# An attention cell on Trainium2: both units' scores from two row tiles of TensorE, and softmax sums from the exponential's accumulation

**Profiler page.** One profiled execution on the slowest core, in us unless ns is written; L12 is line 12 of the kernel. 1 busy time (PEld: TensorE's weight loads), 2 busy tenths in 40 slices (PEclk: granted clock), 3 DMA queues, 4 the chain that ended last, 5 costly groups with the idle time before them and its releaser, 6 DMA issues. The chain is left out here.

```text
span 699.5 us, 14459 instructions; the slowest of 8 cores (691.8 to 699.5 us)
## 1 busy us (share of the span) xinstructions
PE 617.6 (88%) x5125; PEld 373.7 (53%) x5125; DVE 462.5 (66%) x1366; ACT 392.7 (56%) x1005; POOL 139.2 (20%) x197
## 2 busy tenths in 40 slices
PE   5569999999998699999955899999999987996996
PEld 3324455555554466666631355556555545654875
DVE  4458878778783388888886777787777705554122
ACT  3403767677677377777730265666666653873341
POOL 3210101101011177677630010010000005400000
PEclk9856999999999899999975599999999996996999
DMA  5999478397596600000002113905900007000000
GB/s 133 160 200 122 79 137 113 91 113 161 135 122 124 76 3 1 1 2 1 2 1 70 27 43 98 119 5 129 119 2 1 3 1 217 24 2 0 1 1 12
DMA packets 32791, 46.37 MB, mean 66 GB/s; under 512 B 12350, under 2 KB 19654, under 8 KB 32720
## 3 DMA queue, kind: packets, MB, share of 16 engines
q1 hardware_dynamic: 30760, 44.67, 36.6%
q10 hardware_dynamic: 1960, 0.79, 0.8%
HBM read 34.74 MB, written 10.31 MB: 64 GB/s over the span
## 5 line engine op out<-in xcount | busy, mean ns | idle before, releaser
L904 ACT ACTIVATE x_probs<-x_exp_ps 128x400 f32<-128x400 f32 (+1 forms) x384 | 183.9, 505 | 97.2 <-PE x_exp_ps L764 90.8
L736 PE MATMUL x_max_ps<-x_k_st,x_q_st 96*100 96x512 bf16 (+1 forms) x384 | 158.5, 425 | 21.9 <-DMA x_q_st<-x_q_dram 16.5
L973 DVE CUSTOM_DVE_ANT_0 x_piece_masked<-x_max_ps,x_mask_q 100x512 bf16<-100x512 f32 (+1 forms) x192 | 118.9, 657 | 39.0 <-PE x_max_ps L736 36.0
L976 DVE TENSOR_REDUCE x_max_parts<-x_max_ps 100x1 f32<-100x512 f32 (+1 forms) x192 | 115.6, 653 | 34.2 <-PE x_max_ps L736 31.9
L764 PE MATMUL x_exp_ps<-x_q_st,x_k_st 102*128 102x200 bf16 (+1 forms) x768 | 130.4, 253 | 7.4 <-ACT x_probs L904 5.4
L764 PEld LDWEIGHTS x_exp_ps<-x_q_st,x_k_st 102*128 102x128 bf16 (+1 forms) x768 | 70.3, 100 | 65.1 <-ACT x_probs L904 21.1
L736 PEld LDWEIGHTS x_max_ps<-x_k_st,x_q_st 96*100 96x100 bf16 x384 | 49.8, 130 | 76.8 <-DVE x_max_parts L976 23.6
L778 PE MATMUL x_o_ps<-x_probs,x_v 128*18 128x200 f32 x1536 | 84.4, 336 | 1.6 <-ACT x_probs L904 1.6
L760 PE MATMUL x_exp_ps<-x_mask_k,ident_bf 128*128 128x400 bf16 x192 | 65.7, 342 | 3.7 <-ACT x_probs L904 3.7
L648 POOL TENSOR_TENSOR x_k_parts<-x_k_rest,x_k_parts 128x512 bf16<-128x512 f32 (+1 forms) x24 | 26.3, 1102 | 155.1 <-ACT x_k_parts L889 155.1
L895 ACT ACTIVATE x_q_st<-x_misc,row_side 6x400 bf16<-6x400 f32 x32 | 17.1, 580 | 64.5 <-PE x_misc L744 64.5
(11 more groups left out here) (253 smaller groups left out, 972.7 us busy)
## 6 DMA issues: line engine op xcount, KB each, us to landing
x_k_st<-x_k_dram SPq DMA_DIRECT2D x42, 361.0 KB, 13.4
x_k_dram<-x_k_parts SPq DMA_DIRECT2D x24, 361.0 KB, 5.6
x_ctx_raw<-in_ctx SPq DMA_DIRECT2D x8, 704.0 KB
x_k_st<-x_k_dram SPq DMA_DIRECT2D x12, 180.5 KB, 8.7
x_q_st<-x_q_dram SPq DMA_DIRECT2D x42, 50.0 KB, 2.3
moe_w<-in_L_ffn_w SPq DMA_DIRECT2D x1, 2048.0 KB, 10.2
x_q_dram<-x_q_par SPq DMA_DIRECT2D x7, 150.0 KB, 2.2
cell_Wq<-in_L_ffn_Wq SPq DMA_DIRECT2D x1, 384.0 KB
```

Of the source, the lines that this page charges most:

```text
L736: nc.tensor.matmul(max_ps[i % 3][0:S, 0:w], q_st[r][0:SPLIT, h // 2, (h % 2) * S:(h % 2) * S + S], k_st[r][0:SPLIT, h // 2, c0:c0 + w], st ...
L904: nc.scalar.activation(probs[i % (2 * GROUP)][0:k, :], exp_ps[i % 2][0:k, 0:4 * S], ACT.Exp, scale=SCALE).then_inc(xs.exp_out, 1)
L973: nc.vector.tensor_tensor_reduce(piece_masked[:, i % 2, 0:w], piece, mask_q[:, c0:c0 + w], 1.0, LEAST, ALU.add, ALU.max, max_parts[:, h, j ...
L976: nc.vector.tensor_reduce(max_parts[:, h, j:j + 1], piece, AX_X, ALU.max).then_inc(xs.max_out, 1)
```

**Starting point.**

| | us |
|---|---|
| time before, median of 3 runs | 701.68 (700.92 to 703.19) |
| the profiled execution: its own time | 701.21 |
| the profiled execution: span of the slowest core | 699.5 |
| spans of the eight cores | 691.8 to 699.5 |
| busy of that span: TensorE / VectorE / ScalarE / GpSimd | 617.6 / 462.5 / 392.7 / 139.2 |
| scores of the cell, first to last start | 241.0 to 351.5 |

**Reference program.**

```python
for c in range(NUM_NOD):                      # 6 nodes
    q = ew[c, 0] * (nodes[in_q] @ We[eq] + be[eq])
    k = ew[c, 1] * (nodes[in_k] @ We[ek] + be[ek])
    v = ew[c, 2] * (nodes[in_v] @ We[ev] + be[ev])
    o = _mha(q, k, v, Wq[c], Wk[c], Wv[c], Wo[c])
    nodes[c] = act_w[c] * o + q
...
def _mha(q, k, v, wq, wk, wv, wo):            # H = 8, dh = 16
    ...
    scores = jnp.einsum('bqhd,bkhd->bhqk', qh, kh) / jnp.sqrt(jnp.asarray(dh, q.dtype))
    attn = jax.nn.softmax(scores, axis=-1)
    ctx = jnp.einsum('bhqk,bkhd->bqhd', attn, vh).reshape(B, S, d)
    return ctx @ wo
```

**Change tried.** A slot is still half a step, but the scores of both units are made in the first slot of a step: two products of 64 rows each, on rows 0 to 63 and 64 to 127, into the two banks. GpSimd spreads the keys once a step, with four columns instead of eight. Both maxima and both units' exponentials stand together. The exponentials write their row sums as well, and VectorE's sum over the weights falls away. Every linear map is put elsewhere in the slots, `tokens` and `Wo` get a bank of their own, the two banks of outputs become one, and the copies of `Wq` and `Wk` move from ScalarE to VectorE.

```diff
-    EXP, SUM, TURN, OUT = 0, 1, 2, 3
-    COPY_OUT = UNITS - 1 + OUT
-
-    EARLY = ((0, "tokens", -4, 0, B), (1, "Wk", -2, 0, STEPS), (0, "query", -2, 0, STEPS), (1, "last", -2, STEPS, STEPS + B),
-             (0, "Wq", -1, 0, STEPS), (2, "Wv", -1, 0, STEPS))
-    LATE = ((2, "value", -2, 0, STEPS), (0, "Wo", -3, B, STEPS + B), (1, "key", -3, 0, STEPS))
+    OUT_FIRST, TURN_FIRST, TURN_SECOND, OUT_SECOND = 2, 1, 2, 3
+    COPY_OUT = OUT_SECOND
+
+
+    PRODUCTS = ((3, "tokens", -4, 0, B), (1, "Wk", -2, 0, STEPS), (0, "Wq", -2, 0, STEPS), (3, "Wo", -4, B, STEPS + B),
+                (2, "Wv", -2, 0, STEPS), (1, "last", -2, STEPS, STEPS + B),
+                (1, "key", -3, 0, STEPS), (2, "value", -3, 0, STEPS), (0, "query", -3, 0, STEPS))
...
-        kT, k_bd = ring("kT", [D, S], 2), ring("k_bd", [D, HEADS, S], 2)
+        kT, k_bd = ring("kT", [D, S], 2), ring("k_bd", [D, PART, S], 2)
+        within = sb("within", [D, PART])
...
-        J, s_ps, o_ps = ([ps(f"{n}{r}") for r in range(count)] for n, count in (("J", 3), ("s_ps", 2), ("o_ps", 2)))
+        J, s_ps = ([ps(f"{n}{r}") for r in range(count)] for n, count in (("J", 4), ("s_ps", 2)))
+        o_ps = ps("o_ps")
...
-                def spread_keys(u):
-
-                    m, h0 = u // UNITS, u % UNITS * PART
-                    if u % UNITS == 0:
-                        pool.wait_ge(out[1], use[1]["Wk", m] + 1)
-                        after(pool, s_mm, (m - 1) * UNITS)
-                    nc.gpsimd.tensor_tensor(k_bd[m % 2][:, h0:h0 + PART, :], kT[m % 2][:, :].unsqueeze(1).to_broadcast([D, PART, S]),
-                                            sh.head8[:, h0:h0 + PART].unsqueeze(2).to_broadcast([D, PART, S]), ALU.mult
+                def spread_keys(m):
+
+                    pool.wait_ge(out[1], use[1]["Wk", m] + 1)
+                    after(pool, s_mm, (m - 1) * UNITS)
+                    nc.gpsimd.tensor_tensor(k_bd[m % 2][:, :, :], kT[m % 2][:, :].unsqueeze(1).to_broadcast([D, PART, S]),
+                                            within[:, :].unsqueeze(2).to_broadcast([D, PART, S]), ALU.mult
                                             ).then_inc(k_ready, 1)
+
+                nc.gpsimd.tensor_tensor(within[:, :], sh.head8[:, 0:PART], sh.head8[:, PART:HEADS], ALU.add).then_inc(within_set, 1)
+                pool.wait_ge(within_set, 1)
...
-                    if unit_at(t, SPREAD) is not None:
-                        spread_keys(unit_at(t, SPREAD))
-                    if unit_at(t, SUM) is not None:
-                        weigh(unit_at(t, SUM))
+                    for m in steps_at(t, SPREAD):
+                        spread_keys(m)
+                    for m in steps_at(t, 1):
+                        weigh(UNITS * m)
+                        weigh(UNITS * m + 1)
...
-                def scores(u):
-                    m, i = u // UNITS, u % UNITS
-                    if i == 0:
-                        pe.wait_ge(out[0], use[0]["Wq", m] + 1)
-                    pe.wait_ge(k_ready, u + 1)
-                    after(pe, exp_done, u - 1)
-                    nc.tensor.matmul(s_ps[u % 2][0:S, 0:PART * S], qT[m % 2][:, :],
-                                     k_bd[m % 2][:, PART * i:PART * i + PART, :].rearrange("d h k -> d (h k)"),
-                                     start=True, stop=True).then_inc(s_mm, 1)
+                def scores(m):
+
+                    pe.wait_ge(out[0], use[0]["Wq", m] + 1)
+                    pe.wait_ge(k_ready, m + 1)
+                    after(pe, exp_done, m * UNITS)
+                    rows = PART * SIZE
+                    for i in range(UNITS):
+                        nc.tensor.matmul(s_ps[i][0:S, 0:PART * S], qT[m % 2][rows * i:rows * (i + 1), :],
+                                         k_bd[m % 2][rows * i:rows * (i + 1), :, :].rearrange("d h k -> d (h k)"),
+                                         start=True, stop=True).then_inc(s_mm, 1)
...
+                        after(pe, o_out, m)
...
-                    if unit_at(t, 0) is not None:
-                        scores(t)
-                    if unit_at(t, OUT) is not None:
-                        outputs(t - OUT)
-                    for bank, what, m in products(t, EARLY):
+                    for m in steps_at(t, 0):
+                        scores(m)
+                    for m in steps_at(t, TURN_SECOND):
+                        transposes(UNITS * m + 1)
+                    for m in steps_at(t, OUT_FIRST):
+                        outputs(UNITS * m)
+                    for m in steps_at(t, OUT_SECOND):
+                        outputs(UNITS * m + 1)
+                    for bank, what, m in products(t):
                         product(bank, what, m)
-                    if unit_at(t, TURN) is not None:
-                        transposes(t - TURN)
-                    for bank, what, m in products(t, LATE):
-                        product(bank, what, m)
+                    for m in steps_at(t, TURN_FIRST):
+                        transposes(UNITS * m)
...
-                                                   bias=neg_top[u % 2][:, h:h + 1], scale=1.0)
+                                                   bias=neg_top[u % 2][:, h:h + 1], scale=1.0, accum_out=sums[u % RING][:, h:h + 1])
...
-                    if what == "Wq":
-                        after(act, s_mm, (m - 1) * UNITS)
-                        ins = nc.scalar.mul(qT[m % 2][:, :], J[bank][:, 0:S], SCALE)
-                    if what == "Wk":
-                        after(act, k_ready, (m - 1) * UNITS)
-                        ins = nc.scalar.copy(kT[m % 2][:, :], J[bank][:, 0:S])
...
-                    for bank, what, m in products(t, EARLY):
+                    for m in steps_at(t, TURN_SECOND):
+                        transposed(UNITS * m + 1)
+                    for m in steps_at(t, 0):
+                        exponentials(UNITS * m)
+                        exponentials(UNITS * m + 1)
+                    for bank, what, m in products(t):
                         take(bank, what, m)
-                    m = step_at(t, COPY_OUT)
-                    if m is not None and 0 <= m < STEPS:
+                    for m in steps_at(t, COPY_OUT):
                         copy_out(m)
-                    if unit_at(t, TURN) is not None:
-                        transposed(t - TURN)
-                    if unit_at(t, EXP) is not None:
-                        exponentials(t - EXP)
+                    for m in steps_at(t, TURN_FIRST):
+                        transposed(UNITS * m)
...
-                    nc.vector.tensor_reduce(sums[u % RING][:, :], probs[u % RING][:, :, :], AX_X, ALU.add).then_inc(sum_done, 1)
-                    dve.wait_ge(sum_done, u + 1)
...
+                    if what == "Wq":
+                        after(dve, s_mm, (m - 1) * UNITS)
+                    if what == "Wk":
+                        after(dve, k_ready, m - 1)
...
+                    elif what == "Wq":
+                        ins = nc.vector.tensor_scalar(qT[m % 2][:, :], J[bank][:, 0:S], SCALE, None, ALU.mult)
+                    elif what == "Wk":
+                        ins = nc.vector.tensor_copy(kT[m % 2][:, :], J[bank][:, 0:S])
...
-                    if unit_at(t, 0) is not None:
-                        maxima(t)
-                    if unit_at(t, SUM) is not None:
-                        invert(t - SUM)
-                    for bank, what, m in products(t, EARLY) + products(t, LATE):
+                    for m in steps_at(t, 0):
+                        maxima(UNITS * m)
+                        maxima(UNITS * m + 1)
+                    for m in steps_at(t, 1):
+                        invert(UNITS * m + 1)
+                    for bank, what, m in products(t):
                         take(bank, what, m)
-                    if t in CLEAR:
-                        nc.vector.memset(o_ps[t - CLEAR[0]][:, :], 0.0).then_inc(ready, 1)
+                        if what == "Wq" and m > 0:
+                            invert(UNITS * (m - 1))
+                    if t == UNITS * (STEPS - 1):
+                        invert(UNITS * (STEPS - 1))
```

More of the change, by code:

```diff
@@ L1264, in step_at, with products @@
         return m if off == 0 else None
-    def products(t, listed):
+    def products(t):
         found = []
-        for bank, what, at, first, end in listed:
+        for bank, what, at, first, end in PRODUCTS:
             m = step_at(t, at)
@@ L1273, in products, with steps_at @@
         return found
-    order = [[], [], []]
+    order = [[], [], [], []]
     for t in SLOTS:
-        for bank, what, m in products(t, EARLY) + products(t, LATE):
+        for bank, what, m in products(t):
             order[bank].append((what, m))
     use = [{key: k for k, key in enumerate(o)} for o in order]
-    def unit_at(t, lag):
-        return t - lag if 0 <= t - lag < TOTAL else None
+    def steps_at(t, after_first):
+        m = step_at(t, after_first)
```

(51 more changed lines are left out.)

**After the run.** New time over old: 1.0208, so slower.

| | before | after |
|---|---|---|
| time, median of 4 runs, us | 701.50 (700.92 to 703.19) | 716.91 (716.36 to 718.34) |
| ratio to before, 95% interval | | 1.0208 (1.0163 to 1.0253) |
| span of the slowest core in the profile, us | 699.5 | 714.6 |

A forecast was written before the change was run, and what follows sets the result against it. TensorE's order of work was taken to bound the 4.79 us step; afterwards a chain of waits through eight exponentials would, at 4.5 to 4.6 us. The gain, 24 x 0.2 = 5 us, gave 697 us, range 687 to 711.

The forecast's parts named there:

- Fill and drain I count as unchanged: Cell stage, its start and end around the steady steps: claimed to take the same time as before, so no gain or loss.
- The ring that sets the steady step: Cell stage: end of exponentials, reciprocal, weighing, transposes, copy, exponentials; about 2.2 us with hand-offs, plus eight exponentials, sets the step.
- Its other premise: Cell stage before the change: TensorE, busy 85.00 of 85.00 us, bounds the step of 4.79 us by its order of work.
- The price of the accumulation: ScalarE's exponentials: estimated pitch 0.28 to 0.29 us, eight take 2.3 to 2.4 us, step 4.5 to 4.6 us.
- The case named for the other side: Accumulation ends exponentials' overlap: eight take 2.84 us, step 5.05 us, 6 us more, about 708 us; 0.37 chance of slower.
- 14 us: Cell stage gain without a price for accumulation: eight exponentials take 2.0 us, step 4.2 us, 24 x 0.58 us gained.
- The row tiles: TensorE's scores: two row tiles streaming at the same time save about 0.8 us of 1.68 us per step.

**Why the prediction was wrong.**

The forecast was 697 us, with a range of 687 to 711; the kernel took 716.91 us, against 701.50 before. The cell works through 24 steps, each with two units of four heads. The main cause of the loss is its first four steps, in which TensorE waits and then runs at half its clock: they took 24.0 to 29.5 us over the eight cores, with a median of 27.8, where the kernel before took 18.1 to 18.3. That is 9.5 of the 14.8 us that the cell lost at the median; on core 4, which lost most, it is 11.4 of 16.8. Without it, by these sums, the loss would have been about 5 us, inside the range.

- **"Fill and drain I count as unchanged": this is the step that failed.** By it the first steps were to cost nothing. After the first scores ScalarE goes through eight exponentials in a row before it copies the turned tokens, and the weights of that step come through the same eight. TensorE stood idle for 2.0 to 2.7 us right after the first scores. On four cores its granted clock had just come up and fell again to 0.50 (1.2 GHz); on the other four it had been at 0.50 since before the cell's first scores, and stayed there. It was back at 1.00 only 8.8 to 25.7 us after the first scores, against 1.1 to 2.1 us before the change, and steps took up to 8.1 us. With TensorE's product with Wv repeated 18 times more in the second, third and fourth step, ten of them in that idle time, the clock was 1.00 within 4.3 us of the first scores on every core, and the first four steps fell from a median of 27.8 to 22.7 us (the longest from 29.5 to 23.6): TensorE did more and was done earlier. With the tokens' copy moved ahead of the exponentials as well, and 16 repeats instead of 18, the ratio to the kernel before fell from 1.0208 (1.0163 to 1.0253) to 1.0101 (1.0038 to 1.0165).
- **The ring that sets the steady step was right.** The prediction had a chain of waits that closes once a step: the end of the exponentials, reciprocal, weighing, transposes, copy and again exponentials, 2.2 us without the exponentials; the trace after has 2.21. Its other premise, that TensorE's work set the step before because TensorE was busy 85.00 of 85.00 us, is not shown: with only the accumulation added to the kernel before, that figure was the same and the step about 0.1 us longer.
- **The price of the accumulation was put too low.** Eight exponentials were to take 2.3 to 2.4 us, at an estimated 0.28 to 0.29 us from one to the next, a figure that no run shows. Each brought a read of 227 ns, they came 0.32 to 0.33 us apart, and to the next reciprocal it was 2.75 us. So the step became 4.97 us instead of 4.5 to 4.6, and longer than the 4.77 to 4.79 of before. Over the last 19 steps that was a loss of 3.8 us instead of a gain. The case named for the other side, a step of 5.05 us and 708 us, was near in the step, but left out the first steps, and with them the 9.5 us above.
- **Nor would 14 us have come with free sums.** The prediction had a step of 4.2 us for that case. With the sums left out, and the weights so not normalized, the exponentials did take 2.00 us, but the step stayed at 4.67 us, because spreading the keys and weighing two units, three jobs of 0.85 us end to end on GpSimd, close a second ring through TensorE. The prediction did not have it.
- **The row tiles gave what they were to give.** All scores of a step take 0.92 us, where two pairs of 0.84 us stood before, 0.76 us less (0.8 was forecast). But TensorE then waits, 58.09 of 65.00 us busy, so the gain is not seen in the time.

The accumulation put alone into the kernel before cost 0.34% (0.10% to 0.57%), with a step of 4.89 us and no slow first steps. Not tested were the last 1.6 us, between the last scores and the next layer's product, and why the clock comes back 8.8 us after the first scores on one core and 25.7 on another. The repeats still left the first interval at 6.3 to 7.4 us, partly at the half clock, so what the first steps would cost on the full clock throughout is open. The nearest is one core of the kernel with only the tokens' copy moved: its clock was 1.00 from 3.1 us after the first scores on, and the first four steps took 20.5 us, 2.2 more than before the change.

**What to carry to other kernels.**

When work is gathered into larger blocks, look at the first rounds by themselves: nothing overlaps the block's waits there yet, and where TensorE's clock is still low or has just come up, such a wait can cost more than the steady state gains or loses (here 9.5 us at the median against 3.8). Look at every core: the same wait cost 5.7 us on one and 11.4 on another. After the engine that sets the step is relieved, write down every ring of waits, not only the first: here three lay between 4.67 and 4.97 us, and opening one alone gave 0.08 us. An accumulated output is an instruction of its own; with exponentials of 100 columns it raised the distance from start to start by more than a third.

**What the runs showed of the hardware.**

The accumulator's read took 227 ns in the changed kernel (213 where the accumulation was added to the kernel before) and raised the distance of exponentials of 100 x 100 from 0.235 to 0.32 us; 0.09 us of it is not hidden. Two row tiles of 64 rows made four score instructions of 560 ns each in 0.92 us. TensorE's clock stayed at 0.50 in a stretch that shows the engine busy 8.00 of 8.00 us (258 to 266 us on core 3), and was at 1.00 in the same stretch, with 7.46 of 8.00 us busy, where the idle time ahead had been filled with work. So the clock of a stretch is read from its own row of the clock and not from its busy time, and its cause is looked for in what stood ahead.
